# Transposes, masks and inverse deviations moved in a four-layer graph network

## The diff under test

Head: the transposes of both halves come before the projections; the statistics of both halves come before the first application; K and Q of half i go to the two halves of PSUM slot 1+i instead of slots 0 and 1, and the first two chunks of scores wait for one half each; all values follow. The first four matrices are loaded from SyncE's queue behind x, not from ScalarE's. 14 products instead of 8 run on TensorE before the first transpose. Layer 0's loop: the 8 Sign masks of ScalarE move behind the loop (4 before and 4 after the eviction of layer 1's first transposed half), and VectorE's conversion of the edges moves between the two clips of a chunk. Norms: GpSimd computes (variance + epsilon) to the power -0.5 in two instructions; ScalarE's Ln and Exp and four VectorE instructions a norm fall away. GpSimd's first mask for layer 2 now waits until layer 1's input is there.

```diff
@@ -222,7 +222,7 @@
         mv = sb("mv", [P, T, 2])
-        veps, lnv, isd, nwt, rstd = (sb(n, [P, T]) for n in ("veps", "lnv", "isd", "nwt", "rstd"))
+        rstd, minus_half = (sb(n, [P, T]) for n in ("rstd", "minus_half"))
@@ -277,6 +277,10 @@
+        def first_at(i, of_q):
+
+            return slot[1 + i][:, of_q * HALF:(of_q + 1) * HALF]
+
         def tile3(n, k):
@@ -305,6 +309,7 @@
                 sp.dma_start(xin[:, cs], a["x"][:, cs]).then_inc(S[f"x_in{i}"], 16)
+            sp.dma_start(wT[:, 0:4, :], a["matrices"][:, 0:4, :]).then_inc(S["weights0_in"], 16)
             sp.wait_ge(S["x_in1"], 16)
@@ -329,24 +334,36 @@
         def _(pool):
-            pool.memset(ident[:], 0.0).then_inc(S["pool_link"], 1)
-            pool.wait_ge(S["pool_link"], 1)
-            pool.affine_select(out=ident[:], in_=ident[:], compare_op=ALU.not_equal, fill=1.0, base=0,
-                               pattern=[[-1, P]], channel_multiplier=1).then_inc(S["pool_link"], 1)
+            link = Links(pool, S["pool_link"])
+            isds = [0]
+
+            def inverse_deviation(i):
+
+                ts = slice(i * T // 2, (i + 1) * T // 2)
+                isds[0] += 1
+                pool.wait_ge(S["var_ready"], isds[0])
+                link(pool.tensor_scalar(rstd[:, ts], mv[:, ts, 1], LN_EPS, None, ALU.add))
+                pool.tensor_tensor(rstd[:, ts], rstd[:, ts], minus_half[:, ts],
+                                   ALU.pow).then_inc(S["isd_ready"], 1)
+
+            link(pool.memset(ident[:], 0.0))
+            link(pool.affine_select(out=ident[:], in_=ident[:], compare_op=ALU.not_equal, fill=1.0, base=0,
+                                    pattern=[[-1, P]], channel_multiplier=1))
+            pool.memset(minus_half[:], -0.5)
             pool.memset(ones[:], 1.0)
...
             pool.memset(pick_k[:].bitcast(F32), 0.0)
-            pool.memset(pick_q[:].bitcast(F32), 0.0).then_inc(S["pool_link"], 1)
-            pool.wait_ge(S["pool_link"], 3)
+            link(pool.memset(pick_q[:].bitcast(F32), 0.0))
             pool.tensor_copy(identB[:], ident[:])
...
+            for i in range(2):
+                inverse_deviation(i)
             pool.wait_ge(S["hT_psum"], 2)
-            pool.tensor_scalar(hn[:], hn[:], 0.0, None, ALU.max).then_inc(S["pool_link"], 1)
-            pool.wait_ge(S["pool_link"], 4)
+            link(pool.tensor_scalar(hn[:], hn[:], 0.0, None, ALU.max))
             pool.wait_ge(S["rows_in"], 16)
@@ -368,6 +385,8 @@
+                if m in (O0_AT // 2 - 1, CHUNKS0 - 2):
+                    inverse_deviation(0)
                 if m % T and m < CHUNKS0 - 1:
@@ -376,9 +395,14 @@
+            for i in range(2):
+                inverse_deviation(1)
             pool.wait_ge(S["s0_ready"], UNITS0)
+            pool.wait_ge(S["h_ready"], 4)
             for c in range(T):
                 if c == 1:
+                    for i in range(2):
+                        inverse_deviation(i)
                     pool.wait_ge(S["h_ready"], 6)
@@ -386,7 +410,6 @@
-            pool.wait_ge(S["h_ready"], 6)
             pool.tensor_tensor(blocks(xs[:]), blocks(xs[:]), repeat(rows[:, BO2, :], T),
@@ -464,16 +490,15 @@
-                values = acc[:].rearrange("p i c -> p (i c)")
-                h_transposed(0, 0, slot[2])
+                for i in range(NH):
+                    h_transposed(0, i, slot[2])
                 pe.wait_ge(S["weights0_in"], 2 * 16)
                 for i in range(NH):
-                    project_T(0, slot[0], wT[:, WK, :], i).then_inc(S["k_psum"], 1)
-                    project_T(0, slot[1], wT[:, WQ, :], i).then_inc(S["q_psum"], 1)
-                    if i == 0:
-                        h_transposed(0, 1, slot[2])
-                    last = project_rows(values, hT, wT[:, WV, :], i)
-                last.then_inc(S["v_psum"], 1)
+                    pe.wait_ge(S["hT_ready"], i + 1)
+                    for k, (w, done) in enumerate(((WK, "k_psum"), (WQ, "q_psum"))):
+                        mm(first_at(i, k), wT[:, w, :], hT[:, i * HALF:(i + 1) * HALF],
+                           start=True, stop=True).then_inc(S[done], 1)
+                project_values(0)
@@ -532,9 +557,10 @@
-                pe.wait_ge(S["k0_ready"], NH)
-                pe.wait_ge(S["q0_ready"], NH)
                 for n in range(CHUNKS0):
+                    if n < NH:
+                        pe.wait_ge(S["k0_ready"], n + 1)
+                        pe.wait_ge(S["q0_ready"], n + 1)
                     scores(n)
@@ -756,7 +782,7 @@
             pe.wait_ge(S["consts"], 1)
-            keep_clock(slot[0][:, 0:P], 8)
+            keep_clock(slot[0][:, 0:P], 14)
             first_projections()
@@ -771,23 +797,12 @@
-            act.dma_start(wT[:, 0:4, :], a["matrices"][:, 0:4, :]).then_inc(S["weights0_in"], 16)
             with nc.allow_non_contiguous_dma("a few columns, once"):
...
-            isds = [0]
-
-            def inverse_deviation(i):
-
-                ts = slice(i * T // 2, (i + 1) * T // 2)
-                isds[0] += 1
-                act.wait_ge(S["var_ready"], isds[0])
-                link(go(lnv[:, ts], veps[:, ts], ACT.Ln))
-                go(isd[:, ts], lnv[:, ts], ACT.Exp, scale=-0.5).then_inc(S["isd_ready"], 1)
-
             def h_transposed(layer, halves=range(2), at=0):
@@ -800,7 +815,7 @@
                 act.wait_ge(S["k_psum"], i + 1)
-                go(k0T[:, cs], slot[0][:, cs], ACT.Identity, bias=cols[:, 1:2]).then_inc(S["k0_ready"], 1)
+                go(k0T[:, cs], first_at(i, 0), ACT.Identity, bias=cols[:, 1:2]).then_inc(S["k0_ready"], 1)
@@ -840,25 +855,21 @@
-                def edge_mask(c):
-
-                    act.wait_ge(S["edge_relu"], c + 1)
-                    go(mask1[:, c, :], edge[:, c, :], ACT.Sign).then_inc(S["mask1_ready"], 1)
-
                 for n in range(CHUNKS0):
...
                     weights(2 * n)
-                    if EDGES_AT < n <= EDGES_AT + T:
-                        edge_mask(n - EDGES_AT - 1)
                     if n == PREPARE_AT + 1:
                         softplus()
-                    if n == O0_AT // 2 + 2:
-                        inverse_deviation(0)
                     weights(2 * n + 1)
                 inverse_sums(CHUNKS0 - 2)
-                inverse_deviation(0)
                 inverse_sums(CHUNKS0 - 1)
+
+            def edge_masks(chunks):
+
+                for c in chunks:
+                    act.wait_ge(S["edge_relu"], c + 1)
+                    go(mask1[:, c, :], edge[:, c, :], ACT.Sign).then_inc(S["mask1_ready"], 1)
@@ -887,11 +898,9 @@
                 negative(0)
-                inverse_deviation(0)
                 h_transposed(2, [0], at=2)
...
                 upper_parts(0)
-                inverse_deviation(1)
                 stacked_keys(0, range(EARLY_HEADS))
@@ -922,8 +931,6 @@
                     go(tC[:, cs], slot[0][:, cs], ACT.Copy).then_inc(S["rzT2_ready"], 1)
-                for i in range(2):
-                    inverse_deviation(i)
@@ -986,16 +993,15 @@
             for i in range(NH):
-                inverse_deviation(i)
                 h_transposed(0, [i], at=2)
...
             layer0()
+            edge_masks(range(4))
             h_transposed(1, [0])
-            inverse_deviation(1)
-            inverse_deviation(1)
+            edge_masks(range(4, T))
             act.wait_ge(S["beta_e"], 2)
@@ -1011,7 +1017,7 @@
-            isds = [0]
+            stats, isds = [0], [0]
@@ -1030,28 +1036,19 @@
-                ts = half_blocks(i)
-                for t in ts:
+                for t in half_blocks(i):
                     last = v.bn_aggr(mv[:, t, :], bnst[:, t, :])
-                link(last)
-                cs = slice(ts[0], ts[-1] + 1)
-                v.tensor_scalar(veps[:, cs], mv[:, cs, 1], LN_EPS, None, ALU.add).then_inc(S["var_ready"], 1)
-
-            def inverse_std(i):
-
-                ts = half_blocks(i)
-                cs = slice(ts[0], ts[-1] + 1)
+                last.then_inc(S["var_ready"], 1)
+                stats[0] += 1
+
+            def wait_for_rstd():
+
                 isds[0] += 1
                 v.wait_ge(S["isd_ready"], isds[0])
-                link(v.tensor_tensor(nwt[:, cs], isd[:, cs], isd[:, cs], ALU.mult))
-                link(v.scalar_tensor_tensor(out=nwt[:, cs], in0=nwt[:, cs], scalar=-0.5, in1=veps[:, cs],
-                                            op0=ALU.mult, op1=ALU.mult))
-                link(v.scalar_tensor_tensor(out=rstd[:, cs], in0=nwt[:, cs], scalar=1.5, in1=isd[:, cs],
-                                            op0=ALU.add, op1=ALU.mult))
...
-                inverse_std(i)
+                wait_for_rstd()
                 for t in half_blocks(i):
@@ -1077,7 +1074,7 @@
                 v.wait_ge(S["q_psum"], i + 1)
-                v.tensor_scalar(q0T[:, cs], slot[1][:, cs], cols[:, 0:1], None, ALU.add).then_inc(S["q0_ready"], 1)
```

(7 more changed lines are left out.)

## The computation

```python
def _layernorm(x, axis=-1, eps=1e-05):
    m = jnp.mean(x, axis=axis, keepdims=True)
    v = jnp.var(x, axis=axis, keepdims=True)
    return (x - m) / jnp.sqrt(v + eps)

# layer 0: 4 heads of 32, clipped and masked softmax over all nodes
scores = jnp.einsum('bhnd,bhjcd->bhnjc', q, kc) / jnp.sqrt(Dh)
scores = jnp.where(mask == 0, -10.0, jnp.clip(scores, -10.0, 10.0))
ctx = jnp.einsum('bhnjc,bhjcd->bhnd', softmax(scores), vc)
out = ctx @ Wo.T + bo + h     # h: the layer input; then a norm with gamma, beta
# layer 1: one head, e = leaky_relu(e_src + e_dst), softmax where adj > 0, elu
# layer 2: 4 heads of 32, softmax(q k / sqrt(32)) where adj != 0
# layer 3: 8 heads of 16, leaky_relu(e_src + e_dst)
#          + softplus(beta) * log(prior + 1e-6), prior = adj, where adj > 0
```

## The kernel as it stood

| | |
|---|---|
| time, median of 3 | 315.95 us |
| profiled execution, its own time | 315.19 us |
| its span on the slowest core (core 7) | 313.4 us |
| spans of the 8 cores | 310.1 to 313.4 us |
| PE, DVE, ACT, POOL busy, share of the span | 84%, 80%, 66%, 46% |
| PE and DVE in the chain that ended last | 55%, 29% |
| first layer 0 scores start | 20.50 us |
| layer 0's last products end (L554) | 100.96 us |
| PE busy of the 20 us from 40 to 60 us | 16.78 us |

### One profiled run, no edit

How to read it: one execution, slowest core, us unless ns; L and a number is a source line. 1 busy time by engine, 2 the same in 40 slices (tenths; PEclk the granted TensorE clock), 3 DMA queues, 4 the chain that set the end, 5 groups by cost and what they waited for, 6 DMA issues and landing times.

```text
span 313.4 us, 5221 instructions; the slowest of 8 cores (310.1 to 313.4 us)
## 1 busy us (share of the span) xinstructions
PE 262.6 (84%) x2009; PEld 141.3 (45%) x2009; DVE 249.8 (80%) x471; ACT 208.1 (66%) x300; POOL 143.2 (46%) x75
## 2 busy tenths in 40 slices
PE   4587969989877485997979999999999759798885
PEld 4252211213115255975746777777766412122234
DVE  1678898778996948886599888888766899999963
ACT  1145859998762388733559888888713699978932
POOL 4084156673546000004999994000000079978960
PEclk9999999999997857997999999999999958877999
DMA  4698000000000100000441000000000000000001
GB/s 101 176 358 279 1 0 3 0 0 2 0 2 10 59 0 0 2 0 1 136 144 58 2 2 2 0 2 3 2 2 1 0 0 2 0 0 3 0 2 67
DMA packets 3913, 11.15 MB, mean 36 GB/s; under 512 B 688, under 2 KB 944, under 8 KB 3888
## 3 DMA queue, kind: packets, MB, share of 16 engines
q1 hardware_dynamic: 3456, 9.90, 9.6%
q10 hardware_dynamic: 432, 0.92, 1.2%
HBM read 10.29 MB, written 0.52 MB: 35 GB/s over the span
## 4 chain that ended last, share of the span: by engine, by line
PE 55%; DVE 29%; ACT 7%; issue 6%; DMA 2%; DVEq 0%; ACTq 0%
PE psum L417 11%; PE acc L740 7%; PE psum L602 6%; PE acc L622 6%; PE psum L433 5%; DVE ring L1144 3%; DVE ring L1384 3%; PE psum L590 3%; ACT ring L832 2%; DVE bnst L1023 2%; PE acc L590 2%; PE acc L530 2%; DVE maskB L1072 2%; PE acc L733 2%; DMA xin<-in_x 2%
## 5 line engine op out<-in xcount | busy, mean ns | idle before, releaser
L403 POOL TENSOR_TENSOR tiles<-tiles,edge 128x1024 f32<-128x1024 f32 x20 | 46.9, 2379 | 64.2 <-ACT tiles L964 64.2
L384 POOL TENSOR_SCALAR maskB<-v 128x1024 bf16<-128x1024 int32 x8 | 28.9, 3630 | 44.8 <-DVE hn L1057 44.7
L832 ACT ACTIVATE ring<-psum 128x1024 f32<-128x1024 f32 x32 | 32.0, 1020 | 11.8 <-PE psum L514 11.8
L1282 DVE CUSTOM_DVE_ANT_0 ring<-psum,maskB 128x1024 f32<-128x1024 f32 x32 | 38.7, 1215 | 0.0
L904 ACT ACTIVATE ring<-ring,small 128x1024 f32<-128x1024 f32 x32 | 36.6, 1145 | 2.9 <-DVE small L1282 2.9
L376 POOL TENSOR_TENSOR xs<-xs,tC 128x512 f32<-128x512 f32 x13 | 20.4, 1567 | 35.0 <-DVE tC L1154 34.9
L740 PE MATMUL acc<-tiles,v 128*32 128x512 f32 x128 | 33.2, 664 | 1.3 <-POOL tiles L403 1.2
L417 PE MATMUL psum<-ident,ring 128*128 128x128 f32 x256 | 33.4, 273 | 0.0
L417 PEld LDWEIGHTS psum<-ident,ring 128*128 128x128 f32 x256 | 29.4, 141 | 5.6 <-issue 1.8
L1384 DVE SCALAR_TENSOR_TENSOR ring<-psum,vn,edge 128x1024 f32<-128x1024 f32 x24 | 29.1, 1277 | 0.7 <-PE acc L740 0.4
L740 PE MATMUL acc<-ring,v 128*32 128x512 f32 x96 | 26.1, 701 | 1.1 <-DVE hT L1384 1.1
(11 more groups left out here) (245 smaller groups left out, 656.7 us busy)
## 6 DMA issues: line engine op xcount, KB each, us to landing
edge<-in_adjT SPq DMA_DIRECT2D x8, 512.0 KB, 11.3
v<-in_adj SPq DMA_DIRECT2D x8, 512.0 KB, 3.4
rows<-in_rows ACTq DMA_DIRECT2D x1, 640.0 KB, 8.7
xin<-in_x SPq DMA_DIRECT2D x2, 256.0 KB, 6.3
out<-xs SPq DMA_DIRECT2D x2, 256.0 KB, 2.1
wT<-in_matrices SPq DMA_DIRECT2D x1, 320.0 KB, 14.0
wT<-in_matrices ACTq DMA_DIRECT2D x1, 256.0 KB, 4.7
w<-in_L_gnn_W SPq DMA_DIRECT2D x2, 64.0 KB, 12.9
```

Source lines behind the costliest of these rows:

```text
L384: pool.tensor_scalar(maskB[:, c, :], adj_stage[:, c % 2, :].bitcast(I32), 0.0, -BIG, ALU.is_equal, ALU.mult).then_inc(S["maskN_ready"], 1)
L403: pool.tensor_tensor(tile, tile, edge[:, n % T, :], ALU.mult).then_inc(S["p3_pool"], 1)
L832: go(ring[:, u % RING, :], slot[slot0(u)], ACT.Exp, scale=SCALE).then_inc(S["e0_done"], 1)
L1282: v.tensor_tensor_reduce(out=ring[:, w % RING, :], in0=slot[1 - w % 2], in1=maskB[:, w // H0, :], scale=-SCALE, scalar=-FLOOR, op0=ALU.add ...
```

## Measured

Faster: a run takes 4.1% less time than it did.

The changed kernel takes 303.31 us (median of 4 runs, 302.57 to 303.57) beside 316.10 us before (315.81 to 316.25). The ratio is 0.9593 with a 95% interval of 0.9573 to 0.9612: faster by 12.8 us. The forecast of 306.5 us had the direction, and its range of 302.5 to 311.5 us holds the time; it was 3.2 us too careful. Now and then an execution of any of these kernels takes over 1.5% longer than the others of the same kernel, and such an execution is left out of the comparisons.

The account below looks back on a forecast made before the run. Bounds: a serial norm, transpose and projection chain in the head, TensorE held up by VectorE in layer 0's loop, the norm at layer starts. Head -3, loop -4, norms -3.5 sum to -10.5 us; less 1 us: 306.5 us, range 302.5 to 311.5.

Parts of the forecast that it names:

- The head, forecast -3 us: Head: projections end about 3 us sooner, masks 1 and 2 following vn as before; -3 us.
- a faster pace of the first projections: Head: with 14 products ahead, both K and Q pairs run at the faster pace; 1.5 us less.
- the order: Head: second application directly follows the first, near 10.5 us instead of 13.66 us, its transposes standing before the projections.
- The loop, forecast -4 us: Layer 0's loop: both value-product waits go, 1.0 to 1.2 us a pair, four pairs; masks fill ScalarE's later idle time.
- The norms, forecast -3.5 us: Norms around layer 1's start and of layers 2 and 3, plus instructions saved in the loop: about -3.5 us.
- Layer 3's two norms: Layer 3's start: its two norms among those gaining from GpSimd's about 0.6 us against 1.28 us; within the -3.5 us.
- The 1 us taken off for shifting waits: Whole kernel: 1 us deducted from the -10.5 us sum for waits that shift.
- The rival: Norms: GpSimd power at 3 us, exposed in some five norms, ending near 320 us; chance of slower 0.07.

## Looking back

### Why the prediction was right in size, and where it missed

The time fell by 12.8 us, to 303.3 us; forecast were 9.5 us less, 306.5 us. **The main cause is that TensorE waits less, and runs less of its work at half pace, up to layer 2's first scores: of the 10.7 us that the mean core gained, 3.8 us are there by the fifth chunk of layer 0 (chunk 4), 2.3 us come in chunks 4 to 11, 2.8 us in the rest of layer 0 and 1.9 us at the starts of layers 1 and 2.** Behind that nothing was gained. The clock's share is 1.3 us in layer 0's output products, which had run at half pace on 7 of the 8 cores, and 0.9 us at the start of layer 2, where it had fallen on 5.

Putting back one part at a time cost 5.2 us for the norms (308.5 us), 4.6 us for layer 0's loop (307.9 us), 3.0 us for the head's order (306.3 us) and about 1.0 us for the place of the first matrices' load (304.3 us). That these make 13.8 us, near the whole 12.8 us, does not show that the parts are independent: with the norms, the loop or the head's order back, the output products fell to the slow pace on 4, 4 and 3 of the 8 cores, so that the same loss is in three of the four prices. On the mean core the three lost 1.8, 1.5 and 0.6 us from chunk 12 to the end of layer 0, 3.9 us together, where the whole change gained 2.8 us.

- *The head, forecast -3 us.* The forecast was 1.5 us from a faster pace of the first projections and the rest from the order. The projections do end 2.9 us sooner on the mean core (at 15.0 us, before at 17.9 us). The pace came: both pairs take 3.67 us, where the first alone had taken 3.3 to 3.8 us on 7 of 8 cores. But the reason given for it was wrong. The 14 products ahead of the transposes were to keep it; with 8 products it was the same (3.67 us), the projections ended 1.3 us earlier still, and three executions took 302.3, 302.5 and 304.9 us, which cannot be told from 303.3 us. Nor did the old order bring the slow pace back (1.95 us for the first pair). What is left are the earlier x and norm, which close the gap on TensorE behind the 8 products; no run took these away with 8 products. The old order cost 3.0 us when put back: 2.1 us by chunk 4, where x was also 0.4 us later in that execution, and 0.6 us from chunk 12 to the end of layer 0, where the output products were slow on 3 cores.
- *The place of the load was not in the sum.* Before, x shared the first microseconds with 256 KB of matrices, and its first statistics started at 5.2 us on the mean core, after the change at 3.7 us. With the load put back they started at 5.0 us. The kernel lost only about 1 us by it, since the 14 products ahead of the transposes end at 10.0 us on the mean core in either case, when the first half is already normed.
- *The loop, forecast -4 us.* The mechanism held: VectorE's edge conversion behind the clips delayed the scaling that the value products wait for, and the waits of 0.53 and 0.35 us returned when the order was put back. The size was off. The two waits make 0.88 us a pair of chunks and 3.5 us in four pairs, where the forecast counted 1.0 to 1.2 us a pair. In the eight chunks with edges 2.3 us were gained, since the conversion now stands before the second clip and TensorE waits for that clip instead (0.83 us in one chunk of the slowest core). The rest of the 4.6 us lies mostly at the end of layer 0, where the clock fell on 4 cores.
- *The norms, forecast -3.5 us.* The step failed in its price and in its places. The two GpSimd instructions were put at 0.6 us, with no row behind that; they took 0.23 and 1.04 us, and VectorE stood 1.47 us before an application where the older way needed 1.28 us from veps (variance + epsilon) to the application. Layer 2's first norm gained nothing by that: from layer 1's second transposed half to layer 2's first half the mean core takes 26.9 us before and after. Layer 3's two norms were to give something and gave nothing: the stage up to its first transposes is 79.1 us beside 79.0 us. Nor did the instructions saved within the loop give anything in chunks 4 to 11, which take 35.3 us with the new norms and with the old. With the old norms and the clock kept up at the end of layer 0 the kernel took 306.1 us, so 2.8 us are left: on the mean core 0.7 us behind chunk 11, and the rest at the starts of layers 1 and 2, of which 0.8 us is the clock at the start of layer 2.
- *The clock, not forecast.* In the kernel before, layer 0's output products took 3.4 to 3.6 us on 7 of 8 cores and 2.1 us on one; after the change 2.0 us on all 8. With the norms put back 4 cores took 3.3 to 3.8 us again, and with unused products set into TensorE's waits of that kernel all 8 took 2.0 us and the time fell from 308.5 to 306.1 us. That is the difference between a granted clock of 0.50 and of 1.00, the levels 1.2 and 2.4 GHz. With the old norms it fell behind two waits of about 1 us each for VectorE. The Trainium skill says in "TensorE: Matmul & The Clock Gate", "What's actually happening", that a gate sets the array's clock by how busy it has been recently; the run with the added products agrees. What keeps the clock up in the changed kernel is not shown. TensorE's last three waits there, ahead of the last sums, the last values and the output products, add up to 3.05 us (1.21, 0.70 and 1.14), before the change to 3.04 us (1.21, 0.96 and 0.87); and two kernels with the same loop and the same norms as the changed one had slow output products on 2 cores (8 products in the head) and on 3 (the old head order). Cores with the same waits differ, so the changed kernel's 8 fast cores, those of one profiled execution, may in part be luck.
- *The 1 us taken off for shifting waits* had no row behind it. The loop's moved wait and the slow power did cost something, but the clock and the earlier x gave more than both.

That the sum came within 3.2 us is in part luck: the loop and the norms were put too high by themselves, and the clock and the earlier x, which no term named, made up for it. The rival, a power of 3 us exposed in five norms, did not come: it took 1.04 us.

### What to carry to other kernels

A wait of TensorE near a place where its clock may fall can cost more than its length (2.4 us here), and since the slowest core sets the time, it is enough that one of the 8 falls: compare the duration of the same products on every core before pricing such a place. Prices found by putting back one part at a time can hold the same loss more than once; compare them stage by stage before adding them. An instruction moved to an idle engine helps if its old engine was the one waited for, and gives nothing where only its latency counts. And an operation moved out of one wait should be followed to the instruction that it now stands before.

### What the runs showed of the hardware that was not expected

- GpSimd's power of a 128x4 float tile took 1.04 us, an addition of the same tile 0.23 us; VectorE's addition of such a tile had taken 0.17 us. The Trainium skill says in "GPSIMD Engine Reference", section 3.1 "Elementwise — side-by-side cycle accounting", that GpSimd's dispatch has two software hops where VectorE's has one. The additions, 0.23 and 0.17 us, agree in direction; no run here isolates the hops.
- The same kernel (the changed one with the old norms), with the same waits of TensorE to 0.01 us ahead of layer 0's last values, kept a granted clock of 1.00 on one core and fell to 0.50 on another. The output products took 2.06 us on the first and 3.78 us on the second.
- Adding unused products in TensorE's waits made a kernel 2.4 us faster (308.50 to 306.14 us), while in the head 6 of the 14 could be left out without a difference that can be told (303.31 us beside 302.27, 302.54 and 304.89 us).
- In the changed kernel the clock still falls on the 2 slowest cores, 5 and 7, behind layer 2's first scores: 0.50 from 148 to 150 us, and the stage up to layer 3's first transposes takes 79.7 and 79.9 us there, 78.8 to 79.0 us on the others.
